# Reordering the last loads ahead of the accumulator clears, and spreading the zero-row scatters, in a cross-attention and mixture-of-experts kernel

### What does this kernel compute?

```python
# x, ctx_2048: (16, 128, 256)
x = x + wkv(time_decay, time_first, k=layernorm(x), v=ctx_2048)   # a scan over the 128 positions
xt = layernorm(x).reshape(2048, 256)
scores = softmax(xt @ Wg.T)                      # 16 experts in 4 groups of 4
topi = the 4 best experts inside the 2 best groups of the token
y = sum over the 4 chosen e of scores[e] * (silu(xt @ W1[e].T) * (xt @ W3[e].T)) @ W2[e].T
z = (silu(xt @ Ws1.T) * (xt @ Ws3.T)) @ Ws2.T    # shared, inner width 352
out = x + y + z
```

### What was edited?

`load_x(3)` now stands behind weight chunks 2 and 3 (10 of 18 weight slots). `load_ctx(3)` now stands ahead of chunk 4 (3 slots) and of the clears, where it stood behind both. The 16 scatters of zero rows, one behind each of the blocks 0 to 15, now follow the blocks 1, 3, ..., 31.

```diff
             load_x(2)
             load_weights(1)
             load_ctx(2)
-            load_x(3)
             load_weights(2)
             load_weights(3)
+            load_x(3)
+            load_ctx(3)
             load_weights(4)
             sp.wait_ge(zero_made, 1)
             sp.dma_start(region[ZR:ZR + P, :], zero[:]).then_inc(acc_cleared, 16)
             for a in acc_t:
                 sp.dma_start(a, zero[:, 0:C].unsqueeze(1).broadcast_to([P, NB + 1, C])).then_inc(acc_cleared, 16)
-            load_ctx(3)
             sp.wait_ge(table_ready, 1)
...
                     y_rows[:, i % YR, :], None, compute_op=ALU.add).then_inc(scattered[i % YR], 16)
-                if i < E:
-                    pool.indirect_dma_start(region, bass.IndirectOffsetOnAxis(ap=fill_rows[:, i:i + 1].bitcast(U32), axis=0),
+                if i % 2 and i < 2 * E:
+                    e = i // 2
+                    pool.indirect_dma_start(region, bass.IndirectOffsetOnAxis(ap=fill_rows[:, e:e + 1].bitcast(U32), axis=0),
                                             zero[:], None).then_inc(filled, 16)
```

### Where does the old version spend its time?

One profiled execution on the slowest core, in us unless ns is written; L12 is line 12 of the kernel. 1 busy time (PEld: TensorE's weight loads), 2 busy tenths in 40 slices (PEclk: granted clock), 3 DMA queues, 4 the chain that ended last, 5 costly groups with the idle time before them and its releaser, 6 DMA issues.

```text
span 438.6 us, 6409 instructions
## 1 busy us (share of the span) xinstructions
PE 310.7 (71%) x1460; PEld 230.8 (53%) x1461; DVE 198.7 (45%) x593; ACT 160.4 (37%) x461; POOL 222.3 (51%) x217
## 2 busy tenths in 40 slices
PE   0122287029949868789999999999999999994000
PEld 0111264016727645566777777777777777773000
DVE  6479985079999964842212212122121211210045
ACT  1533346004322222124445545455444554542000
POOL 2302221005736727775487886666665666577500
PEclk9999998659968969999999999999999999999555
DMA  7710897901202302373476767666666667645588
GB/s 237 253 45 0 258 323 230 342 6 69 100 37 77 104 26 102 105 217 110 104 142 140 150 130 128 106 114 107 109 114 102 115 105 113 90 54 60 60 271 304
DMA packets 42003, 57.65 MB, mean 131 GB/s; under 512 B 4935, under 2 KB 37831, under 8 KB 41295
## 3 DMA queue, kind: packets, MB, share of 16 engines
q1 hardware_dynamic: 26767, 35.88, 28.1%
q0 software_dynamic: 15216, 21.55, 26.9%
HBM read 29.18 MB, written 28.23 MB: 131 GB/s over the span
## 4 chain that ended last, share of the span: by engine, by line
PE 52%; DVE 24%; issue 7%; SPq 7%; DMA 6%; ACT 2%; POOL 1%; POOLq 0%; DVEq 0%; ACTq 0%
PE bank L668 39%; SPq L408 5%; DVE den L947 5%; PE bank L673 4%; PE bank L662 4%; DMA acc_rows<-y_rows,row_ids 3%; PE bank L722 3%; DMA acc_in<-acc_rows 1%; DVE bb L928 1%; DVE stats L888 1%; DVE h L905 1%; DVE base L914 1%; DVE aa L931 1%; DVE den L938 1%; DVE num L951 1%
## 5 line engine op out<-in xcount | busy, mean ns | idle before, releaser
L527 POOL DMA_INDIRECT acc_rows<-y_rows,row_ids x79 | 123.1, 1558 | 66.2 <-ACT y_rows L652 23.2
L668 PE MATMUL bank<-w_raw,x_r 128*128 x316 | 106.7, 460 | 0.0
L516 POOL DMA_INDIRECT expert_rows<-rows_x,posi x64 | 64.1, 1001 | 61.6 <-DVE posi L1055 43.3
L668 PE MATMUL bank<-w_raw,h_r 88*128 x316 | 81.5, 380 | 0.1
L1145 DVE COPY row_ids<-g_rows 128x1 int32 (+1 forms) x79 | 12.2, 154 | 151.6 <-ACT h L640 151.6
L668 PEld LDWEIGHTS bank<-w_raw,h_r 88*128 88x128 f32 x316 | 59.7, 190 | 20.7 <-issue 0.5
L668 PEld LDWEIGHTS bank<-w_raw,x_r 128*128 128x128 f32 x316 | 53.8, 190 | 17.0 <-issue 0.3
L668 PE MATMUL bank<-w_raw,s_x 128*128 128x352 f32 x128 | 50.9, 526 | 2.1 <-DVE h L908 2.1
L640 ACT ACTIVATE h<-bank 128x176 f32<-128x176 f32 x79 | 25.1, 317 | 61.5 <-PE bank L668 61.5
L646 ACT ACTIVATE h_r<-bank 88x256 f32<-88x256 f32 x79 | 30.0, 380 | 37.3 <-PE bank L673 36.8
L673 PE MATMUL bank<-ident,h 128*88 128x128 f32 x222 | 42.8, 273 | 0.0
(11 more groups left out here) (153 smaller groups left out, 311.9 us busy)
## 6 DMA issues: line engine op xcount, KB each, us to landing
g_rows<-expert_rows SPq DMA_DIRECT2D x79, 136.5 KB, 2.5
acc_rows<-zero SPq DMA_DIRECT2D x2, 2176.0 KB, 36.8
acc_in<-acc_rows SPq DMA_DIRECT2D x16, 256.0 KB, 6.5
w_raw<-in_w_dram SPq DMA_DIRECT2D x3, 1056.0 KB
w_raw<-in_w_dram SPq DMA_DIRECT2D x1, 2112.0 KB
x_in<-in_x_dram SPq DMA_DIRECT2D x4, 512.0 KB, 4.9
v_in<-in_ctx_dram SPq DMA_DIRECT2D x4, 512.0 KB, 7.5
out_dram<-base SPq DMA_DIRECT2D x8, 256.0 KB, 5.5
```

What stands on the lines that cost most here:

```text
L516: pool.indirect_dma_start(region, bass.IndirectOffsetOnAxis(ap=posi[:, g, at:at + 1].bitcast(U32), axis=0), rows_x[:, g % 2, b], None).the ...
L527: pool.indirect_dma_start(acc_dram[i % 2], bass.IndirectOffsetOnAxis(ap=row_ids[:, i:i + 1].bitcast(U32), axis=0), y_rows[:, i % YR, :], N ...
L668: m = pe.matmul(out_, left(c), right(c), start=(c == 0), stop=(c == 1))
```

### How long did it take before?

| what | before |
|---|---|
| device time, median of 3 | 440.48 us |
| profiled execution's own time | 440.62 us |
| its span | 438.6 us |
| PE, DVE, ACT, POOL busy | 310.7, 198.7, 160.4, 222.3 us |
| DMA, 30 to 50 us | busy share 0.20, 71 GB/s |
| DMA, 50 to 90 us | busy share 0.88, 282 GB/s |
| issue of an accumulator clear (L408), in the chain of waits | 23.02 us, from 48.97 us |
| clear, issue to landing | 36.8 us, median |
| last ctx, issue to landing | 12.3 us |
| granted clock of PE, 50 to 90 and 90 to 200 us | 0.83, 0.88 |
| interval between blocks on PE and ACT, steady | 2.49 us |

### Faster or slower?

New time over old: 0.9473, so faster.

The kernel takes 416.38 us, the median of 4 runs (415.08 to 417.24), against 439.94 us (median of 4 runs, 436.89 to 441.26) for the kernel before. The ratio is 0.9473, with a 95% interval of 0.9426 to 0.9520. The profiled execution's span fell from 438.6 to 414.1 us, by 24.5 us.

What follows compares the result with a forecast made beforehand. The prediction took DVE's stall in the recurrence and POOL's lag in the blocks to lie on the chain that sets the end: 440.5 - 17.6 - 7 = 416 us, with 411 to 423 us holding it 8 times in 10.

Steps and rivals of the forecast that it cites:

- The stall goes, 17.6 us: In the recurrence, DVE's idle time from 72.1 to 89.7 us, waiting for the last ctx, goes: 17.6 us saved.
- The stall ends on the chain: DVE's wait in the recurrence lies on the chain that sets the end, so its 17.6 us come off the total.
- The buffer of the last ctx is free at 57.9 us, and it is issued there: In the recurrence, step 3's product frees the buffer at 57.9 us; ctx then has 14 us, enough for 12.3 us.
- A clear holds the queue for 23 us, and later clears run against the first group's row scatters: On SyncE's queue, one clear holds 23 us; moved later, clears meet row scatters some 100 us before anything waits for them.
- An early start of the weights and a new place for the ctx, together, remove the stall: Loads: ctx issued earlier, and 5.4 MB of weights moved from some 25 to 45 us, remove the 17.6 us stall.
- Zero rows behind every block put POOL some 10.6 us behind, and it never catches up: In the blocks, 16 scatter-add and fill pairs at 3.15 against 2.49 us leave POOL about 10.6 us behind to the end.
- About 7 us of the lag go, 6 stay: At the last block, fills in every second block cut POOL's 13.6 us lag by about 7 us, leaving some 6 us.
- The sum, 416 us: Whole kernel: 440.5 us less 17.6 us for the stall and 7 us for POOL's lag gives 416 us.

### Why was the prediction right, and where a step of it failed?

The main cause of the gain: DVE no longer waits for the last ctx. In the kernel before it stood idle for 17.59 us ahead of the product of step 6, because 12.7 MB of transfers came due at 45 us with the ctx as the last of them; moving 5.4 MB of weights ahead of 45 us, or moving the ctx ahead of the last weights and the clears, was each enough to remove that wait. With the new order of loads alone the kernel took 423.70 us against 442.98 us, 19.3 us of the gain. The second cause is POOL's lag, the time from the staging of the last block by ACT to the start of its scatter-add: with the zero rows spread and the loads left alone it took 435.56 us, 7.4 us less.

**The stall goes, 17.6 us.** Right, and mis-sized by 1.5 us. (The recurrence's steps are counted from 0; the stall stands ahead of a product in step 6.) The product of step 6 starts 18.7 us earlier and the first block is staged 19.2 us earlier. Of the excess over 17.6 us, 1.0 us arose ahead of the stall (the aggregation before that product starts at 70.68 instead of 71.73 us) and 0.5 us behind it. The 1.0 us came between 57 and 61 us, where DVE stood idle for 0.78 and 0.35 us for ACT in the kernel before and not at all after; why ACT's input from PE came 0.6 us earlier was not tested.

**The stall ends on the chain.** Right: the product of step 6 is 122.2 us ahead of the first staged block before and 121.7 us after, so no other wait took the gained time. PE's mean granted clock (1.00 is the level of 2.4 GHz, 0.50 that of 1.2 GHz) from 72 to 90 us rose from 0.69, in the stall, where PE was busy for 4.2 of 18 us, to 0.95, where it was busy for 14.1 us. But that way is only 0.5 us shorter; how much of this is the clock's was not separated.

**The buffer of the last ctx is free at 57.9 us, and it is issued there.** Wrong, and it was luck that it did no harm: the true time is earlier. The buffer is free once the product of step 3 has read it. The row at 57.25 us, which the prediction took for that product, is the product of step 5; the product of step 3 is the one that starts at 36.19 us in the kernel before. So the ctx had no wait of its own left at 45 us, and went out at 45.57 us right behind the last x. It landed 20 us ahead of its use; the prediction's own figures (14 us of time, 12.3 us of transfer) left it 1.7 us.

**A clear holds the queue for 23 us, and later clears run against the first group's row scatters.** The 23.02 us are only the part of that clear's issue that lies on the chain; the issue itself took 28.31 us. And the clears did not meet the row scatters. In the changed kernel the clears were issued from 47.41 us, took 18.2 us (median) from issue to landing instead of 36.8 us, and from 72 to 90 us the DMA engines were busy for a share of 0.11 only; the first row scatter starts at 82.5 us. The changed kernel from 72 to 90 us:

```profile
72.00:90.00 18.00, 14.12 (x72) 10.30 (x72) 17.24 (x50) 7.39 (x18) 7.46 (x10) 0.95 0.11 40
```

Filling the empty stretch from 20 to 45 us (242 GB/s after, 24 GB/s before) brought everything forward, the clears too.

**An early start of the weights and a new place for the ctx, together, remove the stall.** The prediction gave both halves of the new order as one cause. Each was enough alone: with the weights back behind the last x the kernel took 418.03 us, with the ctx back behind the clears 416.51 us, against 442.98 us, and neither shows the stall. The first has 0.5 us to spare at that product, the second 3.3 us.

**Zero rows behind every block put POOL some 10.6 us behind, and it never catches up.** Right in the main. Block 16 is staged at about 211.9 + 16 x 2.49 = 251.7 us and its scatter-add starts at 263.95 us in the kernel before, 12.2 us later; 1.1 us of that was there at block 0. From block 17 to block 74 a scatter-add starts every 2.41 us on the mean (266.42 to 403.75 us, 57 intervals), against the 2.49 us of PE and ACT, so POOL does catch up a little, and late: the lag is still 11.0 us at block 54 and 8.1 us at block 74. Then it grows again. The kernel before, staging and scatter-add of block 74 and of block 78, the last:

```profile
395.69 0.37 ACT L652 ACTIVATE y_rows<-bank 128x256 f32<-128x256 f32 x1
399.74 0.38 ACT L652 ACTIVATE y_rows<-bank 128x256 f32<-128x256 f32 x1 [0.81 <-PE bank L668]
403.75 1.55 POOL L527 DMA_INDIRECT acc_rows<-y_rows,row_ids  x1 [0.35 <-issue]
413.29 1.57 POOL L527 DMA_INDIRECT acc_rows<-y_rows,row_ids  x1 [1.04 <-DMA acc_rows<-y_rows,row_ids]
```

The last four blocks are staged in 4.05 us and POOL needs 9.54 us for them. So 5.5 of the 13.6 us at the end arise there, and 7.0 us (8.1 less the 1.1 us of block 0) are what is left of the zero rows' backlog.

**About 7 us of the lag go, 6 stay.** Nearly: mis-sized in the changed kernel itself, where the lag fell from 13.6 to 7.9 us, by 5.7 us. In the pairs that differ only in the zero rows it fell by 7.5 us (13.6 to 6.1 us, loads as before) and by 7.2 us (15.1 to 7.9 us, loads moved). In the changed kernel the lag grew by 2.8 us over the 32 blocks with spread fills (1.1 us at block 0; block 32 staged at about 272.4 us, its scatter-add at 276.31 us), where hardly any growth was forecast. At block 74 it was 3.4 us, and from there to the last block it grew by 4.6 us, as forecast, because the last blocks are staged faster than POOL takes them. POOL after, blocks 74 to 78:

```profile
379.85 1.55 POOL L527 DMA_INDIRECT acc_rows<-y_rows,row_ids  x1 [0.85 <-ACT y_rows L653]
381.96 1.55 POOL L527 DMA_INDIRECT acc_rows<-y_rows,row_ids  x1 [0.56 <-issue]
384.25 1.55 POOL L527 DMA_INDIRECT acc_rows<-y_rows,row_ids  x1 [0.74 <-DMA acc_rows<-y_rows,row_ids]
386.49 1.55 POOL L527 DMA_INDIRECT acc_rows<-y_rows,row_ids  x1 [0.68 <-issue]
388.53 1.57 POOL L527 DMA_INDIRECT acc_rows<-y_rows,row_ids  x1 [0.49 <-issue]
```

A block costs POOL 2.17 us here, not the 1.87 us of a scatter-add and its 0.30 us. Each scatter-add waits for the landing of the one two blocks earlier, and two such starts are 4.3 to 4.5 us apart, with 3.8 us (median) from issue to landing. With only the zero rows spread and the loads as before, the lag was back at 1.1 us at block 74 and still 6.1 us at the end: 5.0 us of this come from the last four blocks. That both kernels with the old order of loads show 1.5 to 1.8 us less lag at the end than their partners is left open.

**The sum, 416 us.** Measured 416.38 us. The stall was put 1.5 us too low and the lag 1.3 us too high; that the two misses cancel is luck, and the forecast of the time is nearer than its terms.

### What carries over to other kernels?

When an engine stands idle and the trace names nothing for it but "issue", look at the transfer that feeds it and add up the bytes that come due ahead of it: here 12.7 MB with itself, all behind one wait. A load that waits for a buffer holds up all that stands behind it in its queue, needed or not; put loads without a wait ahead of it, and the transfer that is needed first ahead of those that are needed last.
Side work on an engine that runs nearly at the pace of the pipeline (2.41 against 2.49 us here) should be spread: of the backlog of 11.1 us that it built up in 16 blocks, 7.0 us were still there 58 blocks later, and spreading it saved 7.4 us. The lag that is left comes from the last blocks, which the scatter-adds, each waiting for the landing of the one two blocks earlier, cannot follow.

### What did the runs show of the hardware?

The issue of a transfer on SyncE is not always short. From 20 to 49 us it took 0.33 to 0.59 us for every load of x, ctx or weights, whatever had been issued just ahead. But the two clears held the queue for 29.48 us with 8.2 MB issued in the 4 us ahead of them, for 28.79 us with 7.7 MB, for 10.13 us with 2.8 MB, and for 8.81 us with 2.3 MB; the ctx right behind them took 5.67 us to issue. The Trainium skill, in "DMA: Bandwidth & Descriptors", section "Issuing engines are not separate DMA queues", calls the sequencer's time to start a DMA usually small relative to the DMA itself; for these clears it was not, 28.79 us for two transfers with 36.8 us (median) from issue to landing.

A scatter-add of 128 rows of 1,024 bytes mostly holds POOL for 1.55 to 1.57 us and a plain scatter of 128 rows of 1,092 bytes for 0.96 to 0.99 us, each with 0.30 us ahead of it when nothing is waited for. From its issue to its landing a scatter-add took 3.5 to 5.2 us in the changed kernel, 3.8 us in the median.
